# Register addresses in one block per tile, and the second layer's products in a row, in a top-2 expert kernel

## The edit

The address of every weight operand that depends on an expert's number is lowered ahead: one block of twelve addresses for each tile (eight of the first layer for tile j + 1 and four of the second for tile j - 1) stands behind the transpose, before the waits of the next tile. The first layer's twelve products and then the second layer's four are issued without interleaving. The number and the shapes of the products are as before.

```diff
--- before.py
+++ after.py
@@ -902,59 +902,65 @@
                     pe.wait_ge(xs_lo, j - 1)
                 pe.transpose(pT[j % 2][:, 0:D], slots[:, j, 0:D], ident[:, :]).then_inc(xs_done, 1)
 
-            def hidden(j, c):
-                x_hi, x_lo = xslot[:, j % NXS, 0, :], xslot[:, j % NXS, 1, :]
-                to = pA(j)[:, c * P:(c + 1) * P]
-                w_hi = w1hi[:, bass.ds(ids[j], 1), c:HID:NCH].rearrange("p a h -> p (a h)")
-                w_lo = w1lo_of[:, bass.ds(ids[j], 1), c:HID:NCH].rearrange("p a h -> p (a h)")
-                pe.matmul(to, w_hi, x_hi, start=True, stop=False)
-                pe.matmul(to, w_hi, x_lo, start=False, stop=False)
-                return pe.matmul(to, w_lo, x_hi, start=False, stop=True)
-
-            def hidden_waits(j):
-                load_ids(j)
+            w1lo_of = w1[:, :, :].rearrange("p e h -> p (e h)").bitcast(F16).rearrange("p (e h) -> p e h", e=E)
+
+            def first_weights(j, c):
+                return [w[:, bass.ds(ids[j], 1), c:HID:NCH].rearrange("p a h -> p (a h)") for w in (w1hi, w1lo_of)]
+
+            def second_weights(r, c):
+                return w2[:, bass.ds(ids[r], 1), c * P:(c + 1) * P].rearrange("p a h -> p (a h)")
+
+            def addresses(j):
+
+                if j < TILES:
+                    load_ids(j)
+                    for c in range(NCH):
+                        for w in first_weights(j, c):
+                            pe.lower_ap(w, for_matmul_weights=True)
+                if j >= 2:
+                    for c in range(NCH):
+                        pe.lower_ap(second_weights(j - 2, c))
+
+            def hidden(j):
                 pe.wait_ge(xs_lo, j + 1)
                 pe.wait_ge(wlo_done, min(j, E - 1) + 1)
                 if j >= NPB:
                     pe.wait_ge(relu_done, j - NPB + 1)
-
-            def result(r, c):
-                w = w2[:, bass.ds(ids[r], 1), c * P:(c + 1) * P].rearrange("p a h -> p (a h)")
-                return pe.matmul(pO[r % 2][:, 0:D], hid[:, r % NHB, c * P:(c + 1) * P], w, start=(c == 0),
-                                 stop=(c == NCH - 1))
-
-            def result_waits(r):
+                x_hi, x_lo = xslot[:, j % NXS, 0, :], xslot[:, j % NXS, 1, :]
+                for c in range(NCH):
+                    to = pA(j)[:, c * P:(c + 1) * P]
+                    w_hi, w_lo = first_weights(j, c)
+                    pe.matmul(to, w_hi, x_hi, start=True, stop=False)
+                    pe.matmul(to, w_hi, x_lo, start=False, stop=False)
+                    ins = pe.matmul(to, w_lo, x_hi, start=False, stop=True)
+                ins.then_inc(l1_done, 1)
+
+            def result(r):
                 pe.wait_ge(relu_done, r + 1)
                 if r >= 2:
                     pe.wait_ge(y_done, r - 1)
                 if r == 1:
                     pe.wait_ge(cf_done, 1)
-
-            w1lo_of = w1[:, :, :].rearrange("p e h -> p (e h)").bitcast(F16).rearrange("p (e h) -> p e h", e=E)
+                for c in range(NCH):
+                    ins = pe.matmul(pO[r % 2][:, 0:D], hid[:, r % NHB, c * P:(c + 1) * P], second_weights(r, c),
+                                    start=(c == 0), stop=(c == NCH - 1))
+                ins.then_inc(l2_done, 1)
 
             slot_transpose(0)
             slot_transpose(1)
             for n in range(NW):
                 pe.wait_ge(w2_in[n], 16)
+            addresses(0)
             for j in range(TILES):
-                hidden_waits(j)
-                for c in range(NCH):
-                    ins = hidden(j, c)
-                    if c == NCH - 1:
-                        ins.then_inc(l1_done, 1)
-                    if j >= 2:
-                        if c == 0:
-                            result_waits(j - 2)
-                        ins = result(j - 2, c)
-                        if c == NCH - 1:
-                            ins.then_inc(l2_done, 1)
+                hidden(j)
+                if j >= 2:
+                    result(j - 2)
                 if j + 2 < TILES:
                     slot_transpose(j + 2)
-            for r in (TILES - 2, TILES - 1):
-                result_waits(r)
-                for c in range(NCH):
-                    ins = result(r, c)
-                ins.then_inc(l2_done, 1)
+                addresses(j + 1)
+            result(TILES - 2)
+            addresses(TILES + 1)
+            result(TILES - 1)
 
             scores(NT - LATE)
             scores(NT - LATE + 1)
```

## What the kernel has to compute

```python
def _L0_attn_ref(x, Wk, bk, Wq, bq, Wv, bv):
    k = jnp.einsum('bsi,oi->bso', x, Wk) + bk      # q, v alike
    scores = jnp.einsum('bqd,bkd->bqk', q, k) * d ** (-0.5)
    scores = jnp.where(causal, scores, -jnp.inf)
    return jnp.einsum('bqk,bkd->bqd', jax.nn.softmax(scores, axis=-1), v)

def _L0_ffn_ref(tensor, Wr, br, W1, b1, W2, b2):
    logits = jnp.einsum('bsd,de->bse', tensor, Wr) + br
    probs = jax.nn.softmax(logits, axis=-1)
    topv, topi = jax.lax.top_k(probs, NUM_SELECTED)
    gate = jnp.sum(jax.nn.one_hot(topi, NUM_BANKS, dtype=tensor.dtype) * topv[..., None], axis=-2)
    h = jax.nn.relu(jnp.einsum('bsd,edh->bseh', tensor, W1) + b1)
    y = jnp.einsum('bseh,ehm->bsem', h, W2) + b2
    return jnp.einsum('bse,bsem->bsm', gate, y)

xn = _layernorm(x, axis=-1)
x = x + _L0_attn_ref(xn, ...) + _L0_ffn_ref(xn, ...)
```

## The kernel as it stood

| | |
|---|---|
| median of 3 runs | 220.14 us (217.83 to 220.53) |
| the profiled execution's own time | 221.11 us |
| its span | 219.3 us |
| TensorE busy | 171.2 us, 78% |
| TensorE weight loads busy | 151.1 us, 69% |
| VectorE, ScalarE, GpSimd busy | 110.3, 111.0, 99.9 us |
| chain that ended last, TensorE's share | 49% of the span |
| granted TensorE clock, mean of the span | 0.906 |

### One profiled run, no edit

The page is one execution under the profiler, slowest core; times in us unless marked ns, Lnnn a source line. Parts: engine busy times, 40 slices in busy tenths (PEclk is TensorE's granted clock), DMA queues, the critical chain, the costliest instruction groups (busy, mean ns, idle before and its releaser), DMA issues.

```text
span 219.3 us, 4809 instructions
## 1 busy us (share of the span) xinstructions
PE 171.2 (78%) x1416; PEld 151.1 (69%) x1416; DVE 110.3 (50%) x422; ACT 111.0 (51%) x321; POOL 99.9 (46%) x133
## 2 busy tenths in 40 slices
PE   6879998889896200189999999999998999878700
PEld 6869467567876200089898998999887989846700
DVE  3617985668886400054555434444343434245495
ACT  0882595689895100055684547556454655336100
POOL 7000048888888888101465454545346344550000
PEclk9985799999999955559999999999999999999985
DMA  5999999931111111694010000001000000006533
GB/s 156 306 282 175 399 424 403 408 114 39 39 36 36 36 36 36 169 299 118 22 40 32 30 27 24 10 24 39 24 18 35 14 32 34 13 0 209 175 97 96
DMA packets 22215, 24.74 MB, mean 113 GB/s; under 512 B 2689, under 2 KB 15499, under 8 KB 22064
## 3 DMA queue, kind: packets, MB, share of 16 engines
q1 hardware_dynamic: 19664, 20.20, 29.8%
q0 software_dynamic: 2528, 4.24, 5.5%
HBM read 16.02 MB, written 9.39 MB: 116 GB/s over the span
## 4 chain that ended last, share of the span: by engine, by line
PE 49%; POOL 22%; DVE 9%; issue 7%; ACT 6%; DMA 4%; another core or an unknown queue 1%; DVEq 0%; SPq 0%; POOLq 0%; ACTq 0%
PE pO L923 23%; POOL slots_dram L355 14%; POOL tick L357 8%; PE pS L910 5%; PE pS L912 5%; PE pS L911 5%; DVE xin L715 4%; PE pT L903 4%; ACT rows L379 3%; PE pS L756 2%; PE pO L858 2%; PE pO L748 1%; DMA xin<-in_L_attn_x 1%; DMA slots<-slots_dram 1%; DMA slots_dram<-rows,slotrow 1%
## 5 line engine op out<-in xcount | busy, mean ns | idle before, releaser
L461 ACT ACTIVATE xT<-pS,b1t 128x128 f32<-128x128 f32 x188 | 53.3, 371 | 64.3 <-PE pS L912 52.9
L923 PE MATMUL pO<-w,xT 128*128 x376 | 82.8, 305 | 2.9 <-ACT xT L461 1.7
L363 POOL DMA_INDIRECT pairs_dram<-ybuf,pair x47 | 46.2, 983 | 61.9 <-DVE ybuf L689 49.7
L923 PEld LDWEIGHTS pO<-w,xT 128*128 128x128 f32 x376 | 56.9, 193 | 4.7 <-issue 4.1
L355 POOL DMA_INDIRECT slots_dram<-rows,slotrow x32 | 32.2, 1006 | 33.4 <-DVE slotrow L551 24.8
L680 DVE CAST xT<-pT 128x128 f16<-128x128 f32 x47 | 13.6, 290 | 63.1 <-PE pT L903 56.8
L910 PE MATMUL pS<-xT,w1hi 128*128 128x128 f16 x188 | 42.5, 226 | 3.0 <-DVE xT L681 2.3
L912 PE MATMUL pS<-xT,w 128*128 128x128 f16 x188 | 42.4, 225 | 0.0
L911 PE MATMUL pS<-xT,w1hi 128*128 128x128 f16 x188 | 42.3, 225 | 0.0
L903 PE MATMUL pT<-ident,slots 128*128 128x128 f32 x47 | 13.2, 286 | 17.9 <-DMA slots<-slots_dram 17.9
L910 PEld LDWEIGHTS pS<-xT,w1hi 128*128 x188 | 21.6, 115 | 5.2 <-issue 5.2
(11 more groups left out here) (117 smaller groups left out, 219.7 us busy)
## 6 DMA issues: line engine op xcount, KB each, us to landing
w<-in_L_ffn_W SPq DMA_DIRECT2D x8, 1024.0 KB, 16.1
slots_dram<-slots SPq DMA_DIRECT2D x1, 2860.0 KB, 14.2
slots<-pairs_dram SPq DMA_DIRECT2D x8, 256.0 KB, 5.2
slots<-slots_dram SPq DMA_DIRECT2D x1, 1495.0 KB, 12.0
xin<-in_L_attn_x SPq DMA_DIRECT2D x4, 256.0 KB, 3.3
b2t<-in_L_ffn_b SPq DMA_DIRECT2D x1, 1024.0 KB
out<-xin SPq DMA_DIRECT2D x8, 128.0 KB, 1.8
slots<-slots_dram SPq DMA_DIRECT2D x1, 780.0 KB, 7.8
```

The costliest lines, as they stand in the source:

```text
L363: pool.indirect_dma_start(pairs_dram, bass.IndirectOffsetOnAxis(ap=pair[:, j:j + 1], axis=0), ybuf[:, j % NYB, :], None, bounds_check=NT * ...
L461: ins = nc.scalar.activation(hid[:, j % NHB, here], pA(j)[:, here], ACT.Relu, bias=b1t[:, c, j:j + 1])
L923: return pe.matmul(pO[r % 2][:, 0:D], hid[:, r % NHB, c * P:(c + 1) * P], w, start=(c == 0), stop=(c == NCH - 1))
```

## Measured

New time over old: 1.0087, so slower.

The changed kernel takes 221.49 us in the median (220.61 to 223.25), the one before 219.88 us (217.83 to 221.31) beside it. The ratio is 1.0087 with a 95% interval of 1.0062 to 1.0113: slower by 0.9%, where 216 us had been forecast.

The account below looks back on a forecast made before the run. The prediction took TensorE to bound the kernel in the expert stage: 220.1 us, less 6 us for fewer fp16-to-fp32 switches, plus 2 us left open by the sequencer, gives 216 us, between 210 and 225.

Parts of the forecast that it names:

- TensorE bounds the expert stage: Expert stage: TensorE's products follow one another without a gap, one tile taking 1.88 us from transpose to transpose.
- each switch from fp16 to fp32 products costs about 0.045 us: TensorE's products in the expert stage: one such switch of four remains, saving 0.13 us in each of 45 tiles, 6 us.
- the sequencer would leave 0.03 to 0.05 us a tile open: TensorE's sequencer, making addresses 0.4 to 0.6 us ahead, leaves small gaps per tile, 2 us lost in sum.
- the 0.55 us put down for them at most: Address block on TensorE's sequencer: twelve register operations of 46 ns each cost 0.55 us at most, fewer if neighbours fuse.
- The strongest way named to the slower side: TensorE's sequencer can't run over 0.3 us ahead: about 0.3 us a tile shows, 8 us more, 228 us; slower: chance 0.25.
- everything behind TensorE waits for it: Expert stage: all work behind TensorE's gapless products waits for TensorE; no size of its own given.
- the rest of the kernel moves with the end of the stage: Kernel outside the expert stage: it shifts with the stage's end, so 220.1 - 6 + 2 gives 216 us.

## Afterwards

### Why the prediction was wrong

The measured cause, outright: the change makes the undisturbed tile, from one transpose to the next with nothing waited for, 0.16 us shorter (1.885 to 1.727 us). This brings GpSimd's scatters of the results closer together, and behind closely spaced scatters signals from TensorE arrive up to 2.1 us late at VectorE and ScalarE, once in three tiles. The stops take 15.6 us of 42 tiles instead of 6.7; the 8.9 us more outweigh the 6.7 us gained. In kernels that store the results from SyncE instead, 1.8 and 3.0 us of stops are left, so the scatters make 13.8 us of the changed kernel's stops and 3.7 before. Spacing the scatters by a memset of 0.40 us, with everything else of the change kept, gave 210.26 us; storing the results from SyncE gave 206.5 us.

- **That TensorE bounds the expert stage and that each switch from fp16 to fp32 products costs about 0.045 us was right.** The forecast was 0.13 us less for each tile, 6 us in all. The undisturbed tile became 0.158 us shorter: the four fp32 products take 0.94 us in a row against 4 x 0.278, so that the first of them too costs no more than the others. With the results stored from SyncE the whole gain is there: 215.03 us in the old order, 206.5 in the new one.
- **That the sequencer would leave 0.03 to 0.05 us a tile open, 2 us in sum, was too much.** The twelve addresses fuse into six operations of 69 to 74 ns. With the gaps between them they take 0.74 us from first to last, more than the 0.55 us put down for them at most, but they were made 1.4 to 0.7 us ahead of the weight load and not 0.4 to 0.6. In the undisturbed tile nothing of the block shows. The strongest way named to the slower side, a sequencer that can't run further ahead than the 0.3 us seen before the change, isn't what happened: the kernel is slower, but for another reason. The block with the old order took 217.53 us, ratio 0.9965. The Trainium skill, "TensorE: Matmul & The Clock Gate", section "Architectural detail: the array is 16× 32×32, not 1× 128×128", gives TensorE's queue 64 entries. The trace agrees as far as it goes: at the block's start the tile's eight fp32 halves with their loads, and the transpose with its own, were still to come, at least 18 instructions.
- **The step that failed is the sentence that everything behind TensorE waits for it, and that the rest of the kernel moves with the end of the stage.** It took the saving of the undisturbed tile times 45, and left the stops between tiles as they were; they grew by 8.9 us in 42 tiles. The trace of the kernel before had the sign: 6.7 us of stops, casts of VectorE that started 1.2 to 1.4 us behind the transpose they waited for, and an idle VectorE (2.26 us ahead of a cast at 131.71) with three scatters just ahead at 127.20, 128.49 and 130.22.
- **Why the stops grow with shorter tiles.** Behind a late cast, one that waits over 1 us for the signal of a transpose that has ended, the next results come in a bunch. GpSimd then scatters three of them, mostly with 1.28 to 1.35 us in between. In the changed kernel the third starts 2.57 to 2.79 us behind the first in all 14 groups, each is followed by a late cast, and the beat goes on to the end. In the old order a tile of 1.89 us often spreads the third scatter to 3.16 us or more, mostly no late cast follows, and the beat dies: 5 late casts. The same three scatters, at 109.28, 110.78 and 112.44 us before and at 109.25, 110.76 and 112.04 after, have no late cast behind them before and one of 1.81 us after. That the results come in a bunch because of the late cast is read from the timelines, not tested by itself. A late cast also costs more now, since only one tile, now shorter, lies between a transpose and the tile that uses it: the tile with the stop takes mostly 2.6 to 3.2 us instead of 1.73 in the new order, and 2.5 to 2.7 instead of 1.89 in the old one.
- **What stays open is how scatters delay another engine's signals, and when.** Shown is that late casts fall from 14 to 4 when the scatters are spread by the memset, and that none is left when they are gone. That three starts within about 3.1 us are the condition is read from where late casts stand, and doesn't hold throughout: in the kernel before, one late cast (185.45) has its three scatters spread over 3.77 us, and with the memset groups of 3.06 us went both ways. Nor need the third scatter have started: of the group at 146.69, 147.97 and 149.32 us in the changed kernel, a signal of 148.31 was already held. Whether the indirect addressing is needed, or any DMA issued from GpSimd does it, wasn't tried. The Trainium skill, "DMA: Bandwidth & Descriptors", section "SWDGE vs HWDGE vs iDMA", describes how VectorE can hold up the descriptors of DMAs issued from GpSimd, and says that DMAs issued from SyncE or ScalarE don't touch this path. That the stops go with the store from SyncE agrees with it; but it tells of GpSimd's descriptors, and here it was signals of TensorE, to ScalarE as well (1.96 us, 148.31 to 150.27), which it doesn't explain.

### What to carry to other kernels

Before you multiply the saving of one undisturbed tile by the number of tiles, take the stage's real length and subtract the undisturbed tiles: what is left are stops, here 6.7 us in 42 tiles, and a shorter tile may feed them: they became 15.6. Look for signals that arrive late, a waiting engine that starts long after the record of what it waits for has ended, and for what a third engine does just then. An engine off the critical path, here GpSimd with its indirect DMAs at 1.3 us intervals, can be made to start its work less closely together, and here that was worth about 9 us.

### What the runs showed of the hardware that was not expected

- Signals from TensorE to VectorE and ScalarE arrived 1.2 to 2.1 us late behind three indirect DMAs of GpSimd that started within 2.57 to 3.09 us of one another (18 late casts in the kernels before and after; before a 19th the three spread over 3.77 us). In the changed kernel the late cast started 4.35 to 4.49 us behind the start of the group's first scatter, all 14 times. With scatters 2.29 us apart or with none this beat wasn't there.
- Only TensorE's signals were held: in the changed kernel all 84 of VectorE's between 100 and 188 us were recorded within 0.02 us of the instruction's end, also one at 148.54 us, while TensorE's of 148.31 took effect at 150.25.
- Register operations for addresses fuse when they stand together: twelve addresses took six operations of 69 to 74 ns, against twelve of 42 to 46 ns, one for each address, when they stand alone.
- Work on GpSimd that is waited for ahead of a second wait is dear: a 0.56 us memset with two waits behind it raised the least distance of two scatters from 1.28 to 2.29 us, a 0.40 us memset without a wait for its end to 1.53.
